# Attention scores of the second graph layer: four small products replaced by one wide product and a relayout transfer

### What is the reference?

```python
e = xl[src] + xr[dst]                                   # (E, 8, 16)
e_act = jnp.where(e > 0, e, NEG_SLOPE * e)
alpha = jnp.einsum('ehc,hc->eh', e_act, att)            # the scores
m = jax.ops.segment_max(alpha, dst, num_segments=N)
ex = jnp.exp(alpha - m[dst])
denom = jax.ops.segment_sum(ex, dst, num_segments=N)
a = ex / (denom[dst] + 1e-16)
out = jax.ops.segment_sum(xl[src] * a[:, :, None], dst, num_segments=N)
```

### What does the change do?

The weights of the scores become one 128x8 matrix `att_h` in place of four zero-padded 128x32 matrices, and one product of 512 columns gives the scores of a quad as 8 rows of 512. ScalarE copies those to SBUF (`alpha_h`) and issues a transfer that lays them out as 32 rows of 128 (`alpha_t`). VectorE scans them from SBUF with a lead of 2 in place of 3. The rows of a quad are ordered by head and then tile, so the penalties of the scans are stored in that order (56 transfers in place of 14, once), and `less_top` puts the columns back in order of tile and head.

```diff
-        att_q = sb("att_q", [P, TQ, TQ * HEADS])
+        att_h = sb("att_h", [P, HEADS])
...
-        seg_max, alpha_t = tops[0:TQ * HEADS], tops[TQ * HEADS:]
+        alpha_t, seg_max = tops[0:TQ * HEADS], tops[TQ * HEADS:]
...
+        alpha_h = hist[0:HEADS, 0:2 * TQ, :].rearrange("p (r t) e -> p r t e", r=2)
...
+        alpha_in = [sem(f"alpha_in{r}") for r in range(2)]
...
             for k, of in ((0, loc), (1, lastf)):
                 for c in range(CH):
-                    sp.dma_start(pen_d[c * TP * HEADS:(c + 1) * TP * HEADS, k * P:(k + 1) * P].rearrange(
-                        "(p h) e -> p h e", h=HEADS), of[:, c, :].unsqueeze(1).broadcast_to([TP, HEADS, P])
-                    ).then_inc(rows_saved, 16)
+                    rows = pen_d[c * TP * HEADS:(c + 1) * TP * HEADS, k * P:(k + 1) * P].rearrange(
+                        "(q h t) e -> t q h e", h=HEADS, t=TQ)
+                    for t in range(TQ):
+                        sp.dma_start(rows[t], of[t:TP:TQ, c, :].unsqueeze(1).broadcast_to([TP // TQ, HEADS, P])
+                                     ).then_inc(rows_saved, 16)
...
             def scores(n, q):
                 i, r = n * QB + q, q % 2
                 pe.wait_ge(leaky_ready, i + 3)
-                for t in range(TQ):
-                    last = mm(bank[(3, 6)[r]][0:TQ * HEADS, 0:P], att_q[:, t, :], hid[:, r, t * P:(t + 1) * P],
-                              start=t == 0, stop=t == TQ - 1)
-                last.then_inc(alpha_done, 1)
+                mm(bank[(3, 6)[r]][0:HEADS, :], att_h[:], hid[:, r, :]).then_inc(alpha_done, 1)
...
             def copy_scores(n, q):
                 i, r = n * QB + q, q % 2
                 act.wait_ge(alpha_done, i + 3)
-                nc.scalar.copy(alpha_t[:, r, :], bank[(3, 6)[r]][0:TQ * HEADS, 0:P]).then_inc(alpha_copied, 1)
+                if i >= 2:
+                    act.wait_ge(alpha_in[r], 16 * (i // 2))
+                nc.scalar.copy(alpha_h[:, r, :, :], bank[(3, 6)[r]][0:HEADS, :].rearrange("p (t e) -> p t e", e=P)
+                               ).then_inc(alpha_copied, 1)
+                act.wait_ge(alpha_copied, i + 3)
+                act.dma_start(alpha_t[:, r, :], alpha_h[:, r, :, :]).then_inc(alpha_in[r], 16)
...
             def run_maxima(n, q):
 
                 i, r, s = n * QB + q, q % 2, q % WRING
-                alpha, fwd = (bank[(3, 6)[r]][0:TQ * HEADS, k * P:(k + 1) * P] for k in range(2))
-                dve.wait_ge(alpha_copied, i + 3)
-                v.tensor_tensor_scan(fwd, pen[:, s, 0, :], alpha, -BIG, ALU.add, ALU.max).then_inc(scan_ahead, 1)
+                fwd = bank[IOTA_BANK][0:TQ * HEADS, P:2 * P]
+                dve.wait_ge(alpha_in[r], 16 * (i // 2 + 1))
+                v.tensor_tensor_scan(fwd, pen[:, s, 0, :], alpha_t[:, r, :], -BIG, ALU.add, ALU.max).then_inc(scan_ahead, 1)
...
-            sweep([(weigh, 1), (run_maxima, 3), (leaky, 4), (one_hots, 2), (transposed_one_hots(1, TQ + 2), 5)])
+            sweep([(weigh, 1), (run_maxima, 2), (leaky, 4), (one_hots, 2), (transposed_one_hots(1, TQ + 2), 5)])
```

More of the change, by code:

```diff
@@ L455, in _ @@
                              zeros[:, 0:D].unsqueeze(1).broadcast_to([P, XROWS // P, D])).then_inc(zeroed, 16)
-            sp.wait_ge(rows_saved, 16 * (2 + 2 * CH))
+            sp.wait_ge(rows_saved, 16 * (2 + 2 * CH * TQ))
             sp.wait_ge(hist_dve, 3)
@@ L1634, in tables, with by_tile, columns @@
                     v.tensor_scalar(w_lr[:], w_lr[:], lng[:, 0:1], None, ALU.mult)
[L1635 to L1638, removed]
+                    v.tensor_scalar(att_h[:], hmask[:], attc[:, 0:1], None, ALU.mult)
                     k = TQ * HEADS
-                    v.tensor_tensor(less_top[:, 0:k], ident[0:2 * k, k:2 * k], ident[0:2 * k, 0:k], ALU.subtract)
-                    v.tensor_copy(less_top[:, k:], ident[0:2 * k, 0:k])
+                    def by_tile(of):
+                        return of.rearrange("p (h t) -> p t h", t=TQ)
+                    def columns(of):
+                        return of.rearrange("p (t h) -> p t h", t=TQ)
+                    v.tensor_tensor(columns(less_top[:, 0:k]), by_tile(ident[0:2 * k, 0:k]), by_tile(ident[0:2 * k, k:2 * k]),
+                                    ALU.subtract)
+                    v.tensor_copy(columns(less_top[:, k:]), by_tile(ident[0:2 * k, k:2 * k]))
                     v.tensor_scalar(w_n[:, D:], w_n[:, D:], -1.0, None, ALU.mult)
@@ L1808, in _ @@
             dve.wait_ge(lrow_in, 16)
-            dve.wait_ge(rows_saved, 16 * (2 + 2 * CH))
+            dve.wait_ge(rows_saved, 16 * (2 + 2 * CH * TQ))
             v.tensor_copy(lrow, lrow_i)
```

### What does the profiler show before the change?

How to read it: one execution, slowest core, us unless ns; L and a number is a source line. 1 busy time by engine, 2 the same in 40 slices (tenths; PEclk the granted TensorE clock), 3 DMA queues, 4 the chain that set the end, 5 groups by cost and what they waited for, 6 DMA issues and landing times.

```text
span 5474.8 us, 53268 instructions
## 1 busy us (share of the span) xinstructions
PE 3124.6 (57%) x17147; PEld 2568.2 (47%) x17150; DVE 2510.4 (46%) x4991; ACT 983.8 (18%) x2130; POOL 3200.3 (58%) x3332
## 2 busy tenths in 40 slices
PE   2444444453777777777536777777784333433355
PEld 2333333342666666665425666666673222332234
DVE  5555555572445444444533444444456222222238
ACT  0000000021222222222111111111124101111115
POOL 6666666636565555555365656666633666666662
PEclk8555555576788888887757888888896555565667
DMA  4151111123555565555234445444542111111112
GB/s 95 46 144 46 46 45 46 45 61 89 138 155 149 153 154 146 147 149 139 74 91 108 126 122 128 123 123 126 126 108 73 46 45 46 47 45 47 45 42 73
DMA packets 601184, 514.24 MB, mean 94 GB/s; under 512 B 99694, under 2 KB 532781, under 8 KB 600910
## 3 DMA queue, kind: packets, MB, share of 16 engines
q0 software_dynamic: 105248, 216.15, 15.6%
q10 hardware_dynamic: 210704, 154.61, 10.2%
q1 hardware_dynamic: 284958, 140.08, 9.6%
HBM read 410.93 MB, written 91.26 MB: 92 GB/s over the span
## 4 chain that ended last, share of the span: by engine, by line
another core or an unknown queue 28%; PE 27%; issue 18%; DVE 18%; ACT 4%; ACTq 1%; DVEq 1%; DMA 1%; POOL 0%; SPq 0%; POOLq 0%
PE bank L695 24%; DVE acc L1528 4%; DVE work L1566 3%; PE bank L700 3%; DVE bank L1551 2%; DVE quads L1541 1%; ACT quads L1256 1%; DVE quads L1553 1%; ACTq L1134 1%; DVEq L378 1%; DVE msg L1937 1%; ACT acc L1097 0%; ACT bank L1105 0%; DVE quads L1832 0%
## 5 line engine op out<-in xcount | busy, mean ns | idle before, releaser
L1528 DVE TENSOR_TENSOR acc<-bank,acc 128x512 f32 x588 | 402.5, 685 | 1298.1 <-remote 926.1
L695 PE MATMUL bank<-quads,work 128*128 128x128 f32 x3920 | 657.5, 317 | 379.3 <-issue 260.3
L695 PEld LDWEIGHTS bank<-quads,work 128*128 128x128 f32 x3920 | 612.5, 229 | 535.3 <-issue 404.5
L1105 ACT COPY bank<-zeros 128x384 f32<-128x384 f32 x588 | 283.3, 483 | 2084.2 <-DVE acc L1528 1494.6
L585 POOL DMA_INDIRECT g<-xl,srct x392 | 373.2, 952 | 283.5 <-issue 149.1
L585 POOL DMA_INDIRECT g<-a_src,srct x392 | 377.7, 964 | 249.2 <-issue 116.4
L585 POOL DMA_INDIRECT nodes<-xl,srct x390 | 370.0, 949 | 256.3 <-issue 142.7
L585 POOL DMA_INDIRECT nodes<-a_src,srct x390 | 376.1, 964 | 233.2 <-issue 114.5
L695 PE MATMUL bank<-quads,g 128*128 128x128 f32 x1568 | 350.2, 392 | 283.9 <-issue 156.1
L585 POOL DMA_INDIRECT g<-x,srct x392 | 370.5, 945 | 216.8 <-issue 115.6
L585 POOL DMA_INDIRECT work<-x,srct x390 | 372.3, 955 | 201.8 <-issue 110.1
(11 more groups left out here) (384 smaller groups left out, 5966.8 us busy)
## 6 DMA issues: line engine op xcount, KB each, us to landing
partial<-acc ACTq DMA_DIRECT2D x196, 288.0 KB
work<-local_rank ACTq DMA_DIRECT2D x392, 128.0 KB
work<-xr_by_rank SPq DMA_DIRECT2D x784, 64.0 KB
work<-b_by_rank SPq DMA_DIRECT2D x784, 64.0 KB
work<-in_rel_t ACTq DMA_DIRECT2D x196, 128.0 KB
g<-acc SPq DMA_DIRECT2D x126, 64.0 KB, 1.9
g<-in_x,srct POOLq DMA_INDIRECT x392
scan_penalties<-work SPq DMA_DIRECT2D x14, 448.0 KB
```

The source lines that it names most:

```text
L695: return nc.tensor.matmul(to, lhsT, rhs, start=start, stop=stop, skip_group_check=True)
L1105: nc.scalar.copy(partial_bank(l, i)[:, P:QE].rearrange("p (t e) -> p t e", e=P), zeros[:, 0:P].unsqueeze(1).broadcast_to([P, TQ - 1, P])). ...
L1528: v.tensor_tensor(window, partial_bank(l, q)[:, :], window, ALU.add).then_inc(partial_copied, 1)
```

### How long did it take before?

| what | value |
|---|---|
| time, median of 3 runs | 5478.77 us (5470.62 to 5491.88) |
| profiled execution: its own time, its span | 5476.58 us, 5474.8 us |
| busy share of the span: TensorE, VectorE, ScalarE, GpSimd | 57%, 46%, 18%, 58% |
| score products in the stretch 2100 to 2300 us: instructions, busy | 240, 39.06 us |
| the same stretch: granted TensorE clock, DMA share, GB/s | 0.85, 0.55, 147 |
| VectorE's two scans of one quad, 1900 to 2400 us, mean each | 416 ns, 407 ns |
| ScalarE's copy of the scores in that stretch, mean | 255 ns |

### Did it help?

New time over old: 1.0049, so close to no change.

| | before | changed |
|---|---|---|
| median of 22 runs each | 5491.78 us (5470.62 to 5506.27) | 5519.61 us (5489.56 to 5543.59) |
| ratio, 95% interval | | 1.0049 (1.0035 to 1.0062) |
| profiled execution, span | 5474.8 us | 5505.4 us |

The change makes the kernel slower by 0.5%: 27 us by the ratio, or 0.14 us for each of the 196 rounds. I had forecast +115 us.

What follows compares the result with a forecast made beforehand. A loop across engines through ScalarE was taken to set each second-layer round; 0.79 us added less 0.18 saved, about +0.6 us over 196 rounds, gave +120, taken as +115: 5594 us, range 5505 to 5690.

Steps and rivals of the forecast that it cites:

- the loop through ScalarE: Second layer's sweep: TensorE's scores, ScalarE's two copies, last expanding product, slope, VectorE's leaky maximum, next scores set each round.
- a chance of 0.80: The chance given to the changed kernel being slower by over 0.5%.
- Whatever is put between the scores and the copy of the sums lengthens the round.: Second layer's sweep: ScalarE's longer copy (+0.34 us) and the relayout's issue (+0.45) were to lengthen each round.
- "196 rounds" times a difference: Second layer's sweep: about +0.6 us per round (0.79 - 0.18) over 196 rounds was to give +120 us, taken as +115.
- The copy of 512 elements: ScalarE's score copy, 512 elements per partition in place of 128, was to take 0.60 us, not 0.26: +0.34.
- The issue of the relayout: Issuing the transfer on ScalarE ahead of the copy of the sums was to add 0.45 us with small gaps.
- The single product: One score product of 512 columns on TensorE in place of four was allowed a saving of 0.15 to 0.2 us.
- That the transfer would land in time: The relayout transfer has most of a round to land before VectorE's scans, so few waits were expected.
- In most rounds TensorE, not ScalarE, is the late one.: Rival: additions fit ScalarE's idle time, savings of 0.2 us or so a round, about 5440 us; faster by over 0.5%: 0.10.
- the earlier scan: VectorE's scans move earlier but off the loop; the rival counted them with fewer weight loads, saving 0.2 us or so a round.

### Why was the prediction right in its direction and wrong in its size?

**The main cause.** The change costs 27 us by the ratio (1.0049) and not the 115 to 120 us forecast, because the loop through ScalarE that it lengthens by 1.08 us a round does not set the mean round of this sweep. The mean round is 6.6 to 6.8 us, and it hangs on the gathers (GpSimd's indirect transfers of source rows): with two of the four gathers of each quad left out and everything else in place, the kernel before went from 5493.48 to 4996.85 us, its mean round from 6.63 to 4.21 us. While the four gathers are there, ScalarE waits 1.9 to 2.9 us a round for TensorE on either side of its work in the loop (0.78 with half of the gathers), and most of what ScalarE is given is taken out of those waits: its block between the scores and the end of the copy of the sums grew from 0.92 to 2.00 us, the waits before and behind it shrank from 2.88 to 1.91, and the round grew by 0.13.

**The range.** The measured 5519.61 us lies inside my range of 5505 to 5690, near its lower end. That is the width of the range and not the mechanism: the change is a quarter of what I forecast, and the ratio of 1.0049 lies just below the 0.5% beyond which I had put a chance of 0.80. The direction was right, but the reason that gave it its size was not.

**"Whatever is put between the scores and the copy of the sums lengthens the round."** This is the step that failed. I had read it from one good round, where TensorE's last expanding product started 0.06 us behind the copy of the sums. In that round it is true. But good rounds are not the mean: that one took 5.1 us, a tenth of all took 4.6 or less, and the mean is 6.63. Three runs show it on the chip. With the relayout transfer left out of the changed kernel the ratio to before was 1.0061, no better than with it. With its issue moved behind the slope it was 1.0036, and the waits took up the 0.90 us that left the block. With a further 0.56 us of ScalarE a round it was 1.0081, 17 us more where the full price is 110. The short rounds obeyed the step: the tenth percentile, 5.07 us in the changed kernel, was 4.18, 4.18 and 5.63 in these three. The mean round did not: it is 6.76 us in the changed kernel and 6.78, 6.76 and 6.78 in these.

**"196 rounds" times a difference.** The sum +0.6 us x 196 assumed that a difference in a good round is one in every round. With the single product alone in the kernel before, the tenth percentile of the rounds fell from 4.60 to 4.18 us and the median from 6.01 to 5.68, and the kernel took 1.0026 of the time before: 39 of 180 rounds were longer than 8 us where 33 had been, and they took 430 us where those took 333, more than the others saved.

**The terms.** The copy of 512 elements was right: +0.34 us forecast, +0.31 or 0.32 measured. The issue of the relayout was too small: I took 0.39 us from the issue of another transfer, it is 0.71 us itself, 0.78 with its gaps, against +0.45. The single product was right in size inside the changed kernel, 0.16 us a round (four products there: ratio 1.0105 against 1.0049) for an allowance of 0.15 to 0.2 that no row had given (the busy times that I cited differ by 0.06), and worth nothing in the kernel before. With the terms as measured my sum would have been 1.08 - 0.16 = 0.92 us a round, +180 us (an estimate), still further from the 27: the terms do not explain the miss. That the transfer would land in time was right: where its issue came latest, 75 quads waited 2.4 us for it in all.

**"In most rounds TensorE, not ScalarE, is the late one."** My way to the other side, a kernel of about 5440 us, had ScalarE's idle time take up the additions, and that is what happened, though the kernel did not get faster, as that way had it. TensorE is late, but not by its number of columns: with 512 fp32 columns less in each round the kernel before stayed at 1.0021 and the changed one at 1.0034, while the granted clock fell from 0.84 to 0.72 and TensorE was busy for longer (798 us of 1000, not 754). And with half of the gathers TensorE did all its products for a quad in 4.1 us, at a granted clock of 1.00. What the earlier scan is worth was not run by itself.

**Where the time is.** ScalarE's waits are for signals that come after TensorE's recorded work. From 1390 to 2560 us I compared each start of ScalarE's score copy and slope with the recorded end of the product that it waits for, or with ScalarE's own last end where that is later. In the kernel before these delays sum to 357 us in 177 rounds, 2.0 us a round, and 66 of them, longer than 2 us each, hold 232 of the 357. In the changed kernel the sum is 219 us, 1.3 a round; with half of the gathers (1390 to 2080 us) it is 0.16 a round, and none is longer than 2 us. Signals of ScalarE and VectorE were taken up within 0.06 us in the same stretch. Of the 66 long delays 62 ended within 0.3 us of the end of a gather's issue on GpSimd or while GpSimd had issued none for a while (over 1 us to the next), and such moments are only half of the stretch. So the long delays go, in time, with GpSimd's issuing one gather right behind another.

**Still open.** That is a tie in time and not a mechanism: why TensorE's signals wait for the gathers was not shown, and no run took the issue of the gathers apart from their transfers. Part of the 2.42 us that half of the gathers give back is TensorE's clock, granted at 0.85 before and at 1.00 then (the score products took 1.32 us and 1.07). The gathers are not late: from the 13th quad on, the last gather of a quad was issued 60 to 83 us before the quad was transposed. Nor is it the sum of the traffic, for 208 GB/s moved with half of them and 152 with all. GpSimd issues one gather in 0.94 us with 0.30 to 0.31 between, as these rows of the timeline before show:

```profile
2108.22 0.94 POOL L585 DMA_INDIRECT g<-xl,srct  x1 [0.30 <-issue]
2109.47 0.94 POOL L585 DMA_INDIRECT g<-xl,srct  x1 [0.30 <-issue]
```

So four need 5.0 us, more than the 4.1 of a round with two. This bounds the mean from below, but it leaves 1.6 us of 6.6 unexplained, and most of that is no work of GpSimd's: it waited 105.6 of 600 us for room in its ring, 1.2 us a round:

```profile
POOL nodes L585 <- issue: 74.0, 174, 1.4
POOL g L585 <- issue: 71.6, 163, 4.3
...
POOL nodes L585 <- DVE msg L1852: 59.8, 16, 6.3
...
POOL g L585 <- DVE msg L1852: 45.8, 15, 4.8
```

(The waits of GpSimd, 1500 to 2100 us: who, for whom, us in total, times, longest.) What makes up the 0.5% that is left cannot be split either: the variants of the changed kernel with more or less ScalarE work, and without the transfer, lie between 1.0036 and 1.0081, with intervals that overlap. Whether the change would cost its full 1.08 us a round beside half of the gathers was not run.

### What carries over to other kernels?

Before a difference is multiplied by the number of rounds, compare the round that it was read in with the mean round (here 4.6 to 5.1 us against 6.63): the gap between them is time that something else sets, and added work can hide in it as saved work can vanish in it. Compare the percentiles as well: here three changes of ScalarE's work moved the tenth percentile by their full size and the mean hardly at all. To find out what sets the mean, halve the work of each engine in turn, the one off the loop too; here it was GpSimd, which issued its gathers 60 us and more ahead of their reader. Read the granted clock beside each such run: with less work on TensorE it fell from 0.84 to 0.72, and the busy time did not.

### What did the runs show of the hardware?

- TensorE's signals can come long after the recorded end of its products. In the kernel before the copy of the scores started 1.01 us on average after that end, with half of the gathers 0.17 us. The longest such wait of its timeline between 2104 and 2130 us, the eight score products of a quad, the gathers that GpSimd issued meanwhile until its ring was full, and the copy that waits for the products:

```profile
2104.91 1.06 PE L695 MATMUL bank<-quads,att_q 128*32 128x128 f32 x8 [0.43 <-issue]
...
2106.97 0.94 POOL L585 DMA_INDIRECT nodes<-xl,srct  x1 [0.30 <-issue]
2108.22 0.94 POOL L585 DMA_INDIRECT g<-xl,srct  x1 [0.30 <-issue]
2109.47 0.94 POOL L585 DMA_INDIRECT g<-xl,srct  x1 [0.30 <-issue]
2110.72 0.94 POOL L585 DMA_INDIRECT g<-xl,srct  x1 [0.31 <-issue]
2111.96 0.94 POOL L585 DMA_INDIRECT g<-xl,srct  x1 [0.30 <-issue]
2115.02 0.26 ACT L1229 COPY tops<-bank 32x128 f32<-32x128 f32 x1 [9.81 <-remote]
...
2120.65 0.95 POOL L585 DMA_INDIRECT g<-xl,srct  x1 [7.74 <-DVE msg L1852]
```

- The granted clock was 1.00 with half of the gathers, where TensorE is busy 596 of 600 us; 0.85 with all of them, busy 456 of 600; and 0.72 with all of them and 512 fp32 columns less a round, busy 798 of 1000.
- A transfer of 8 rows to 32 rows of 512 bytes took ScalarE's sequencer 0.71 us to issue, the store of 288 KB 0.39.
